# The skip term of a gated long convolution, moved from a matmul to a ninth element of a sum

**Profiler page.** The page is one execution under the profiler, slowest core; times in us unless marked ns, Lnnn a source line. Parts: engine busy times, 40 slices in busy tenths (PEclk is TensorE's granted clock), DMA queues, the critical chain, the costliest instruction groups (busy, mean ns, idle before and its releaser), DMA issues.

```text
span 227.1 us, 2903 instructions
## 1 busy us (share of the span) xinstructions
PE 209.5 (92%) x860; PEld 147.3 (65%) x860; DVE 147.5 (65%) x302; ACT 92.2 (41%) x217; POOL 158.2 (70%) x188
## 2 busy tenths in 40 slices
PE   5599999593999999969999999999999899999994
PEld 6554654261676667736877677767876588878882
DVE  2658972989967474894657675695756837443334
ACT  3575893001932268054542121333531345744320
POOL 4199999998969499609939499719436554646860
PEclk9999999999699999999999999999999999999999
DMA  6899600410000006000000000000000000000001
GB/s 192 311 405 359 222 12 0 124 62 1 0 3 0 0 0 208 26 0 0 25 0 26 0 0 25 25 0 3 23 0 23 0 26 25 23 0 26 23 23 46
DMA packets 7742, 12.87 MB, mean 57 GB/s; under 512 B 1360, under 2 KB 5552, under 8 KB 7728
## 3 DMA queue, kind: packets, MB, share of 16 engines
q1 hardware_dynamic: 7728, 12.69, 16.4%
HBM read 10.59 MB, written 2.10 MB: 56 GB/s over the span
## 4 chain that ended last, share of the span: by engine, by line
PE 66%; DVE 14%; POOL 6%; issue 6%; ACT 4%; DMA 2%; SPq 0%; DVEq 0%; POOLq 0%; ACTq 0%
PE Y L691 16%; PE M L709 9%; PE M L711 9%; PE M L710 9%; PE Y L692 8%; PE T L664 4%; POOL kv L299 4%; PE R L734 3%; PE Y L709 2%; PE Y L710 2%; PE Y L711 2%; DVE mixT L820 2%; DVE stats L834 2%; DVE z_sb L812 2%; DMA x_sb<-in_x 2%
## 5 line engine op out<-in xcount | busy, mean ns | idle before, releaser
L299 POOL TENSOR_TENSOR kv<-vT,cT 128x512 f32<-128x512 f32 x63 | 66.7, 1079 | 12.6 <-ACT vT L519 12.6
L691 PE MATMUL Y<-kv,toep 128*128 128x512 f32 x128 | 66.7, 603 | 7.1 <-DVE z_sb L812 4.3
L444 POOL TENSOR_TENSOR we_f<-we_f,ge 128x256 f32<-128x256 f32 x60 | 44.0, 733 | 37.5 <-issue 17.1
L812 DVE TENSOR_TENSOR z_sb<-Y,cT 128x512 f32<-128x512 f32 x64 | 43.2, 685 | 29.4 <-PE Y L692 29.4
L709 PE MATMUL M<-we_hi,xnT_hi 128*128 128x512 f32 x98 | 43.4, 443 | 3.1 <-ACT ge L584 1.6
L692 PEld LDWEIGHTS Y<-kv,toep 128*128 128x128 f32 x128 | 24.5, 192 | 31.2 <-issue 31.2
L711 PE MATMUL M<-we_hi,xnT_lo 128*128 128x512 f32 x98 | 38.7, 395 | 0.0
L710 PE MATMUL M<-we_lo,xnT_hi 128*128 128x512 f32 x98 | 38.6, 394 | 0.0
L692 PE MATMUL Y<-kv,toep 128*128 128x256 f32 x128 | 38.5, 383 | 0.0
L820 DVE TENSOR_REDUCE mixT<-z_sb 128x256 f32<-128x2048 f32 x16 | 36.5, 2279 | 0.8 <-PE T L664 0.8
L691 PEld LDWEIGHTS Y<-kv,toep 128*128 128x128 f32 x128 | 23.5, 189 | 14.2 <-issue 7.3
(11 more groups left out here) (99 smaller groups left out, 271.6 us busy)
## 6 DMA issues: line engine op xcount, KB each, us to landing
cT<-in_ctxt SPq DMA_DIRECT2D x4, 512.0 KB, 5.4
toep<-in_toep SPq DMA_DIRECT2D x4, 512.0 KB, 8.0
ctx_sb<-in_ctx SPq DMA_DIRECT2D x4, 512.0 KB, 4.6
we_f<-in_we SPq DMA_DIRECT2D x2, 1024.0 KB, 13.1
out<-we_f SPq DMA_DIRECT2D x16, 128.0 KB, 1.7
x_sb<-in_x SPq DMA_DIRECT2D x3, 512.0 KB, 8.9
x_sb<-in_x SPq DMA_DIRECT2D x2, 256.0 KB, 3.6
be_f<-in_be SPq DMA_DIRECT2D x12, 8.0 KB
```

What stands on the lines that cost most here:

```text
L299: return eng.tensor_tensor(kv[:, h % KVS], vi, cj, ALU.mult)
L444: pool.tensor_tensor(acc2[:, g % 2, b], acc2[:, g % 2, b], ge[:, n % GES], ALU.add).then_inc(sum_s, 1)
L691: pe.matmul(y, toep[:, h, 0:P], m, start=True, stop=False)
L812: dve.tensor_tensor(z_sb[:, q % 2, h % QH], Y[(H * g + h) % Y_BANKS][:].rearrange("p n (j i) -> p n j i", i=J), ci.broadcast_to([P, LB * B ...
```

**Starting point.**

- time, median of 3: 230.0 us
- profiled execution, its time: 228.9 us
- profiled execution, its span: 227.1 us
- TensorE matmuls busy: 209.5 us (92%)
- GpSimd busy: 158.2 us (70%)
- VectorE busy: 147.5 us (65%)
- ScalarE busy: 92.2 us (41%)
- TensorE share of the chain that ended last: 66%
- VectorE, GpSimd share of that chain: 14%, 6%
- read and written in HBM: 10.59 MB, 2.10 MB

**Task.**

```python
# 16 batches, 128 channels = 16 heads x 8, length 256; x1 = x2 = ctx
kv = vr[:, :, :, None, :] * x2r[:, :, None, :, :]              # i, j: 8 x 8 pairs in each head
y = irfft(rfft(kv, n=fft_size) * k_f, n=fft_size)[..., :L]     # causal convolution along l
skip = bias.reshape(H, num_heads)[None, :, :, None, None]      # a bias for each (h, i)
y = y + kv * skip
out = einsum('bhijl,bhil->bhjl', y, x1r)                       # sum over i, weighted by ctx
...
x = x + tanh(g_xattn) * out        # v is the layernorm of x
x = x + tanh(g_ffn) * moe(layernorm(x))                        # 8 experts, top 2
```

**Patch.** The skip term is formed with positions on the partitions. VectorE multiplies the transposed v by a bias row (`biased`), GpSimd multiplies by ctx for a whole group at once (`products`), VectorE sums over the eight i of each head (`skip_sum`), and GpSimd multiplies by ctx_j and writes the result as a ninth element beside the eight weighted ones (`skip_term`), which the existing reduction takes in. The matmul `sum_heads`, `bias_term`, `add_bias_term`, the natural ctx and its loads go, and `residual` adds x directly.

```diff
-AT_PRODUCTS, AT_V = (10, 1), (10, 1)
-AT_SKIP, AT_TERM, AT_XT = (14, 1), (14, 1), (15, 0)
+AT_V = (10, 1)
+AT_BIASED, AT_SKIP, AT_SKIP_SUM = (11, 1), (12, 1), (15, 1)
-FIRST_SKIP, FIRST_TERM = 6, 6
-FIRST_PRODUCTS, POOL_LEAD, GATES_LEAD = 4, 6, 5
+FIRST_SKIP, FIRST_SUM, POOL_LEAD, GATES_LEAD, SKIP_LEAD, NINTH_LEAD = 2, 3, 6, 5, 4, 5
...
-        z_sb = sb("z_sb", [P, 2, QH, LB * BG, J, J])
+        z_sb = sb("z_sb", [P, 2, QH, LB * BG, J, J + 1])
...
-            load_ctx(0)
-            sp.dma_start(bias_sb[:], bias.rearrange("(s o) -> s o", o=1)).then_inc(g_in, 16)
+            sp.dma_start(bias_row[:], bias.partition_broadcast(P)).then_inc(g_in, 16)
...
-            def products(g, c):
-                pool.wait_ge(ctx_s, 16 * (g + 1))
-                wait_v(pool, g, c)
-                if g > 0:
-                    pool.wait_ge(turn_s, turn_count(SKIP, g - 1, c))
-                pool.tensor_tensor(half(w_sb, c), half(v_sb, c), half(ctx_sb, c), ALU.mult).then_inc(w_s, 1)
-            def add_bias_term(g, c):
-                pool.wait_ge(t_s, HALF * g + c + 1)
-                after(pool, x1_s, HALF * g)
-                pool.tensor_tensor(half(xt_sb, c), x_sb[:, (g * BG + BH * c) * L:(g * BG + BH * (c + 1)) * L],
-                                   half(t_sb, c), ALU.add).then_inc(xt_s, 1)
+            def products(g):
+                for c in range(HALF):
+                    pool.wait_ge(vb_s, HALF * g + c + 1)
+                pool.wait_ge(cT_in[g], 16)
+                after(pool, u_s, g)
+                pool.tensor_tensor(w_sb[:].rearrange("p m h i -> p m (h i)"), vbT[:].rearrange("p n b s -> p (n b) s"),
+                                   cT[:, g % 2].rearrange("p n b s -> p (n b) s"), ALU.mult).then_inc(w_s, 1)
+            def skip_term(g, q):
+                pool.wait_ge(u_s, g + 1)
+                after(pool, mixT_s, QUADS * g + q - 1)
+                hs = slice(QH * q, QH * (q + 1))
+                u = u_sb[:, g % 2, :, hs].rearrange("p m h -> p h m").unsqueeze(3).broadcast_to([P, QH, LB * BG, J])
+                cj = cT[:, g % 2].rearrange("p n b (h j) -> p h (n b) j", j=J)[:, hs]
+                pool.tensor_tensor(z_sb[:, q % 2, :, :, :, J], u, cj, ALU.mult).then_inc(ninth_s, 1)
...
-                for c in range(HALF):
-                    for p in bias_due(slot, AT_PRODUCTS, FIRST_PRODUCTS, POOL_LEAD - 2):
-                        products(p, c)
-                    for p in due(slot, AT_XT, POOL_LEAD - 3):
-                        add_bias_term(p, c)
+                for p in first_due(slot, AT_SKIP, FIRST_SKIP, SKIP_LEAD):
+                    products(p)
+                for q in range(QUADS):
+                    for p in due(slot, (QH * q, 0), NINTH_LEAD):
+                        skip_term(p, q)
...
-                o = T[c][:].rearrange("p n s -> p (n s)")
-                pe.matmul(o, head_bias[:], half(w_sb, c), start=True, stop=True).then_inc(turn_s, 1)
...
-            def bias_term(g, c):
-                dve.wait_ge(turn_s, turn_count(SKIP, g, c))
-                after(dve, xt_s, HALF * (g - 1) + c + 1)
-                dve.tensor_tensor(half(t_sb, c), T[c][:].rearrange("p n s -> p (n s)"),
-                                  half(ctx_sb, c), ALU.mult).then_inc(t_s, 1)
+            def biased(g, c):
+                if g == 0 and c == 0:
+                    dve.wait_ge(g_in, 48)
+                dve.wait_ge(turn_s, turn_count(V, g, c))
+                wait_vT(dve, g, c)
+                after(dve, w_s, g)
+                dve.tensor_tensor(vbT[:, :, BH * c:BH * (c + 1), :], T[c][:].rearrange("p (n b) s -> p n b s", n=LB),
+                                  bias_row[:].unsqueeze(1).unsqueeze(1).broadcast_to([P, LB, BH, S]), ALU.mult).then_inc(vb_s, 1)
+            def skip_sum(g):
+                dve.wait_ge(w_s, g + 1)
+                after(dve, ninth_s, QUADS * (g - 1))
+                dve.tensor_reduce(u_sb[:, g % 2], w_sb[:], op=ALU.add, axis=mybir.AxisListType.X).then_inc(u_s, 1)
...
             def reduce(g, q):
                 dve.wait_ge(z_s, H * g + QH * (q + 1))
+                dve.wait_ge(ninth_s, QUADS * g + q + 1)
...
-                                         scalar=g_tanh[:, 0:1], in1=half(xt_sb, c), op0=ALU.mult, op1=ALU.add).then_inc(x1_s, 1)
+                                         scalar=g_tanh[:, 0:1], in1=x_sb[:, (g * BG + BH * c) * L:(g * BG + BH * (c + 1)) * L], op0=ALU.mult, op1=ALU.add).then_inc(x1_s, 1)
```

More of the change, by code:

```diff
@@ L85, in due, with first_due @@
     return (g + at[1],) if slot >= later and h == at[0] and 0 <= g + at[1] < G else ()
-def bias_due(slot, at, first, later=0):
-    return due(slot, at, later) + ((0,) if slot - later == first else ())
+def first_due(slot, at, first, later=0):
+    return due(slot, at, later) + ((0,) if slot == first else ())
 def unit_at(slot):
@@ L116, in bank_before @@
     return max((j + 1 for j in range(k) if unit_bank(j) == unit_bank(k)), default=0)
-V, SKIP, MIX, XN = "v", "skip", "mix", "xn"
+V, MIX, XN = "v", "mix", "xn"
 TURNS = [(V, 0)]
@@ L125 @@
         TURNS += [(_kind, _g) for _g in due(_slot, _at)]
-    TURNS += [(SKIP, _g) for _g in bias_due(_slot, AT_SKIP, FIRST_SKIP)]
 def scale_count(g, c):
@@ L136, in turn_count, with build @@
     return HALF * TURNS.index((kind, g)) + c + 1
-def build(nc, x, bias, ctx_in, ctxt_in, g_xattn, g_ffn, toep_in, wr, we, be, out):
+def build(nc, x, bias, ctxt_in, g_xattn, g_ffn, toep_in, wr, we, be, out):
     es = ExitStack()
@@ L152, in build @@
         ident = sb("ident", [P, P])
-        head_ones = sb("head_ones", [P, P])
-        head_bias = sb("head_bias", [P, P])
         toep = sb("toep", [P, H, L])
@@ L163, in build @@
         be_r = sb("be_r", [PARTS * BG * E, BG, F], F32R)
-        bias_sb = sb("bias_sb", [P, 1])
-        bias_g = sb("bias_g", [P, 1])
+        bias_row = sb("bias_row", [P, S])
         g_raw = sb("g_raw", [P, 2])
@@ L181, in build @@
         shift = sb("shift", [P, B])
-        ctx_sb = sb("ctx_sb", [P, BG, L])
         v_sb = sb("v_sb", [P, BG, L])
-        w_sb = sb("w_sb", [P, BG, L])
-        t_sb = sb("t_sb", [P, BG, L])
-        xt_sb = sb("xt_sb", [P, BG, L])
+        vbT = sb("vbT", [P, LB, BG, S])
+        w_sb = sb("w_sb", [P, LB * BG, H, J])
+        u_sb = sb("u_sb", [P, 2, LB * BG, H])
         vT = sb("vT", [P, 2, LB, BG, S])
@@ L227, in build @@
         x_half_in = [sem(f"x_half_loaded{c}") for c in range(HALF)]
-        x_in, ctx_s = [sem(f"x_loaded{g}") for g in range(G)], sem("ctx_loaded")
+        x_in = [sem(f"x_loaded{g}") for g in range(G)]
         cT_in = [sem(f"ctxT_loaded{g}") for g in range(G)]
@@ L233, in build @@
         ident0, ident_s = sem("ident_zeroed"), sem("ident_ready")
-        ones0, ones1, ones_s = sem("ones_filled"), sem("ones_cut"), sem("ones_ready")
-        head_bias_s = sem("head_bias_ready")
         iota_s, eps_s, tanh_s, gains_s = sem("iota_ready"), sem("eps_ready"), sem("tanh_ready"), sem("gains_ready")
@@ L241, in build @@
         rstd_s, shift_s = sem("rstd_ready"), sem("shift_ready")
-        v_s, w_s = sem("v_ready"), sem("w_ready")
+        v_s, vb_s, w_s, u_s, ninth_s = sem("v_ready"), sem("biased_vT_ready"), sem("w_ready"), sem("skip_sum_ready"), sem("skip_term_ready")
         v_first_s, vT_first_s = sem("first_v_ready"), sem("first_vT_ready")
         mean_s, square_s = sem("mean_ready"), sem("square_sum_ready")
-        t_s, xt_s = sem("bias_term_ready"), sem("xt_ready")
         turn_s = sem("turn_ready")
@@ L315, in load_x @@
                              x[:, g * BG:(g + 1) * BG]).then_inc(x_in[g], 16)
-            def load_ctx(g):
-                after(sp, t_s, HALF * g)
-                sp.dma_start(ctx_sb[:], ctx_in[:, g * BG:(g + 1) * BG]).then_inc(ctx_s, 16)
             def load_ctxT(g):
@@ L325, in load_ctxT @@
                 after(sp, kv_s, H * (g - 1) - 1)
+                after(sp, ninth_s, QUADS * (g - 1))
                 sp.dma_start(cT[:, g % 2], ctxt_in[g]).then_inc(cT_in[g], 16)
@@ L357, in _ @@
                         load_ctxT(g)
-                for g in bias_due(slot, AT_TERM, FIRST_TERM, 2):
-                    if g + 1 < G:
-                        load_ctx(g + 1)
                 for g, u in unit_at(slot):
@@ L382, in _ @@
                                pattern=[[-1, P]], channel_multiplier=1).then_inc(ident_s, 1)
[L384 to L390, removed]
@@ L508, in normalise @@
                     act.wait_ge(turn_s, turn_count(V, g - 1, 1))
-                    act.wait_ge(w_s, HALF * g)
                 for b in range(BH * c, BH * (c + 1)):
@@ L544, in logistic @@
                 act.wait_ge(tdiff_s, g + 1)
-                act.wait_ge(gains_s, 3)
+                act.wait_ge(gains_s, 2)
                 after(act, gk_s, g)
@@ L593, in _ @@
             act.activation(g_tanh[:], g_raw[:], ACT.Tanh).then_inc(tanh_s, 1)
-            act.wait_ge(gains_s, 3)
-            act.wait_ge(ones_s, 1)
```

(25 more changed lines are left out.)

**Forecast.** TensorE's queue was taken to set the end from 110 us on, but not alone earlier. 3.9 us gained less about 1.2 us given back made 2.7 us, so 227.3 us, 8 times in 10 between 224.2 and 231.2 us.

**After the run.** The edit saved 1.1% of the run time.

The changed kernel takes 227.25 us (median of 4 runs, 226.46 to 227.77), the kernel before 229.94 us beside it: a ratio of 0.9886, 95% interval 0.9845 to 0.9927. That is 2.7 us less. Medians in this text are over all runs of a kernel; ratios leave out disturbed runs. The profiled execution took 227.77 us with a span of 225.9 us, against 228.9 and 227.1 us before.

What follows compares the result with a forecast made beforehand.

Steps and rivals of the forecast that it cites:

- I count half of the matmuls, 3.9 us, as real: Skip matmuls of batch groups 2 and 3, in or next to the stretch TensorE binds: their removal gains 3.9 us.
- the 7.8 us of busy time: TensorE time of all the removed skip matmuls, of which the forecast counted half as gained.
- the stretch from 110 us on: Part of the kernel where TensorE is never idle (30.00 of 30.00 us), so its queue sets the end.
- The other half falls where GpSimd feeds TensorE: The other half of the removed skip matmuls falls into the first two groups, where GpSimd feeds TensorE.
- 1.2 us is given back early on: Early on, where GpSimd and VectorE run level with TensorE, about 1.2 us of the gain is lost.
- The waits moved as the prediction said: First two groups: VectorE loses its 4.4 us wait for GpSimd's sum, but each reduction newly waits for GpSimd's ninth element.
- GpSimd's and VectorE's sums: Added work over the kernel: GpSimd 1.7 us more, VectorE 9 us more in all, the latter mostly in slack.
- The way to slower, 232.6 us: Groups 0 and 1: TensorE starves 2.5 us for products, some 4 us for skip-term waits, against 3.9 us gained; slower 0.25.

Runs made afterwards that it cites:

- run 16: Not a follow-up run: in the text "run" is a verb, both kernels idle 0.31 us and run 16 matmuls of 16 columns.

**Why the prediction was right, and which of its terms were not.**

**The main cause.** The change gains what TensorE no longer does, and only where TensorE alone sets the pace. With matmuls of the old size put back into the changed kernel in the old places, it took 230.24 us, as much as the kernel before (ratio 1.0043, 1.0006 to 1.0081); without them 227.25 us. Among executions whose granted clock had a mean of at least 0.999, the change brings 2.2 us (228.8 to 226.6 us) and the matmuls take 1.9 us of that back. Of the four pairs of matmuls, 7.3 us together in TensorE's queue, one is kept in full: the interval from the end of convolution 46 to that of 47 (counted from 0) went from 4.52 to 2.80 us. Two were worth nothing in the first 30 convolutions, where GpSimd feeds TensorE: these took 60.18 us before, 60.41 us after, and 60.42 us after with the matmuls back. One, behind convolution 30, was turned into a new wait of TensorE for the experts' gates: 4.51 us before, 4.38 us after.

**The time, 227.3 us forecast, 227.25 us measured.** That these agree so closely is luck. The mechanism was right in the main, but of the 3.9 us counted as gained from two pairs 1.9 us came, and of the 1.2 us counted as lost early on 0.2 us. Behind the last convolution the changed kernel is 0.58 us shorter, for which the forecast had no term (last section). Of the 2.7 us between the medians, the executions without a fall of the clock show 2.2 us; the rest may lie in how often the clock fell in the runs of either kernel.

**"I count half of the matmuls, 3.9 us, as real."** This is the step that failed. First its size: the 7.8 us of busy time contain overlaps of pipelined matmuls, and in the queue the pairs take 2.16 + 3 x 1.72 = 7.3 us; the two late ones take 3.4 us. Second its content: of the two late pairs only the one behind convolution 46 paid. The forecast put both into or next to the stretch from 110 us on. The pair behind convolution 30 stood at 72.6 us, in a stretch where TensorE lost 3.7 of 30 us. In the kernel before it would have paid even there: with the matmuls left out of it that interval fell from 4.51 to 2.82 us. What the forecast had at nothing is the new order on GpSimd. In the kernel before, GpSimd had the rest of the gates (`gate_parts`) done at 71.09 us, before TensorE came to the matmuls:

```profile
70.84 0.25 POOL L424 TENSOR_TENSOR gate_parts<-gate,gate_r 128x32 f32<-128x32 f32 x1
72.59 1.88 PE L679 MATMUL T<-w_sb,head_bias 128*128 128x512 f32 x4
```

In the changed kernel the 2.4 us product of the next group stands ahead of it in GpSimd's order, the rest is done at 73.92 us, and TensorE idles 1.39 us. Behind convolution 46 the same order costs nothing, as the rest is done at 123.59 us and TensorE comes at 124.56 us. Moving only the first half of the gate work ahead of the product left the interval at 4.39 us; with the product behind both halves the idle time was gone and the interval 3.19 us. The time of that kernel did not fall by as much as can be measured (ratio to the kernel before 0.985, 0.9806 to 0.9894, against 0.9892, 0.9823 to 0.9961, without the move).

**"The other half falls where GpSimd feeds TensorE."** Right, and the runs bear it out from three sides: leaving the matmuls out of the kernel before shortened the first 30 convolutions by 0.6 us of the 3.9 us that stood there; putting them into the changed kernel cost nothing; leaving out GpSimd's 20.4 us of skip work in the changed kernel, and the waits on it, shortened them by 5.9 us and the time to 221.24 us.

**"1.2 us is given back early on."** The size was near, but the net was not. Against the kernel before with only its matmuls left out (59.57 us for the first 30 convolutions) the new order costs 0.84 us there; the two early pairs, which the forecast had at nothing, gave 0.61 us. Net the changed kernel is 0.23 us behind the kernel before by its second profile, and 0.08 us ahead by the first. The larger give-back, 1.6 us behind convolution 30, was not forecast. The waits moved as the prediction said, with other sizes: TensorE's waits for pair products rose from 2.0 to 6.2 us and those for VectorE fell from 4.3 to 1.5 us; VectorE's wait of 4.4 us for GpSimd's sum is gone, and the new one for the ninth elements is 1.8 us. The kernel before had a stretch at a granted clock of 0.61 between 56 and 60 us, so the comparison of these slots is good to somewhat under a microsecond.

**GpSimd's and VectorE's sums.** The forecast had GpSimd 1.7 us up at most. Its skip work went from 20.0 to 20.4 us, with 0.68 us for a skip term and 2.37 us for a product; all of GpSimd went from 158.2 to 157.0 us, 1.0 us of work on the old bias matrix having gone too. The Trainium skill (GPSIMD Engine Reference, section 3.1, Elementwise — side-by-side cycle accounting) gives about 2.6 cycles at 1.2 GHz for an element of an operation with two inputs. For 1,024 elements that is an estimate of 2.2 us; the trace agrees nearly, with 2.37 us. VectorE was forecast at 9 us more and has 7.8 us more. That it lies mostly in slack is shown: with all of it kept and GpSimd's share gone the kernel took 221.24 us.

**The way to slower, 232.6 us.** It took TensorE to starve for 2.5 us for the products and 4 us for skip terms, against the gain. The first came nearly: the product at slot 2 delays convolution 3 by 1.35 us, and GpSimd's wait of 1.49 us for the first skip sum delays convolution 6 by 1.37 us. But the pair that is gone behind convolution 6 gave 2.3 us of it back, so the first seven intervals took 11.36 us before and 11.75 us in the second profile after. The second did not come: VectorE's waits for skip terms are 1.8 us in all, and TensorE waits less for VectorE than before.

What stays open is why the steps between the unit matmuls behind the last convolution are shorter.

**What to carry to other kernels.**

Work taken off the busiest engine pays only in the slots where nothing else is nearly as late. Count it slot by slot, and look at what the next instruction waits for in the new order: here one change took 1.72 us of matmuls away and made the gates behind them about 3 us later, and TensorE idled 1.39 us. On an engine that works in program order, put a long new operation behind the short ones that another engine waits for. And take the length of removed matmuls from the step between starts in the timeline, not from their busy time.

**What the runs showed of the hardware that was not expected.**

TensorE's granted clock fell in single stretches of a few microseconds, in a different place from one execution to the next, after the same work. With the products behind the gates' rest (length, busy us and instructions of TensorE, clock, DMA share, GB/s):

```profile
190.00:192.00 2.00, 2.00 (x14) 1.00 0.00 0
192.00:194.00 2.00, 1.69 (x13) 1.00 0.00 0
194.00:196.00 2.00, 2.00 (x12) 0.72 0.19 66
196.00:198.00 2.00, 2.00 (x6) 0.50 0.00 0
198.00:200.00 2.00, 2.00 (x10) 0.93 0.00 0
```

In the unaltered kernel, the same work 1.33 us later by its own span:

```profile
193.33:195.33 2.00, 1.69 (x13) 1.00 0.00 0
195.33:197.33 2.00, 2.00 (x14) 1.00 0.19 66
197.33:199.33 2.00, 2.00 (x10) 1.00 0.00 0
```

At 0.50 the clock is at the lower of its two levels, 1.2 of 2.4 GHz. Ahead of it both kernels run the units without a gap, idle 0.31 us and run 16 matmuls of 16 columns; one clock falls and the other does not. The same 127 matmuls from there to the end took 28.85 us and 27.22 us. A fall costs about 1.6 us here, more than half of what the change brings, so two single profiles are compared by intervals between like instructions, and times by several runs.

The steps between the matmuls of the experts' units, at a granted clock of 1.00 in both kernels, are not the same either. Behind the last convolution 161 such steps take 37.56 us in the kernel before and 36.65 us in the changed one. Longer waits of TensorE there take back 0.36 us, which leaves nearly all of the 0.58 us by which the changed kernel is shorter behind that convolution. These are the first and the last of the same 45 matmuls, in the kernel before (44 steps in 10.27 us):

```profile
213.25 0.40 PE L709 MATMUL Y<-we_hi,xnT_hi 128*128 128x512 f32 x1
223.52 0.40 PE L711 MATMUL M<-we_hi,xnT_lo 128*128 128x512 f32 x1
```

and in the changed one (9.97 us):

```profile
211.16 0.39 PE L675 MATMUL Y<-we_hi,xnT_hi 128*128 128x512 f32 x1
221.13 0.39 PE L677 MATMUL M<-we_hi,xnT_lo 128*128 128x512 f32 x1
```

The changed kernel with the matmuls put back has the shorter steps (36.66 us for the 161), and the kernel before with its matmuls left out the longer ones (a median of 234 ns against 227 ns). So the removed matmuls are not the reason. The change also makes other tiles, so that those that stay may lie elsewhere in memory; no run tests whether that is it.
